# Attention: value tile 7 of every head in high and low parts instead of full fp32

**Trace summary.** How to read it: one execution, slowest core, us unless ns; L and a number is a source line. 1 busy time by engine, 2 the same in 40 slices (tenths; PEclk the granted TensorE clock), 3 DMA queues, 4 the chain that set the end, 5 groups by cost and what they waited for, 6 DMA issues and landing times.

```text
span 1725.0 us, 30537 instructions
## 1 busy us (share of the span) xinstructions
PE 1660.5 (96%) x9262; PEld 1368.8 (79%) x9262; DVE 1165.6 (68%) x2371; ACT 1105.1 (64%) x1684; POOL 949.1 (55%) x834
## 2 busy tenths in 40 slices
PE   7999999999999999999986999999999999999996
PEld 7987667767677777775665899999999999999992
DVE  6437777777777777778697666666665566556554
ACT  3222888778878878877586566665665566556544
POOL 2321888888888888886764343333434333343422
PEclk9999999999999999999997999999999999999998
DMA  8676211111111111112663997897987887788776
GB/s 242 191 219 198 55 50 50 49 49 49 49 49 49 49 49 49 49 49 62 228 238 111 296 276 220 252 268 208 280 240 192 230 260 216 213 247 240 188 194 218
DMA packets 103716, 276.88 MB, mean 161 GB/s; under 512 B 19833, under 2 KB 37625, under 8 KB 93625
## 3 DMA queue, kind: packets, MB, share of 16 engines
q1 hardware_dynamic: 78169, 213.29, 37.8%
q0 software_dynamic: 25440, 62.27, 17.3%
HBM read 194.75 MB, written 63.72 MB: 150 GB/s over the span
## 4 chain that ended last, share of the span: by engine, by line
PE 84%; DVE 6%; DMA 3%; issue 3%; POOL 2%; ACT 2%; SPq 0%; DVEq 0%; ACTq 0%; POOLq 0%
PE p_prj L91 25%; PE a_op L886 11%; PE a_mp L845 8%; PE a_sp L904 7%; PE p_at_ps L91 7%; PE p_logit_ps L91 6%; PE e_qp L91 5%; PE a_op L877 4%; PE p_ht_ps L2060 3%; PE e_vp L91 3%; PE p_at_ps L2083 2%; DVE part_max L763 2%; PE a_sp L908 1%; PE a_shared L863 1%; PE a_mp L848 1%
## 5 line engine op out<-in xcount | busy, mean ns | idle before, releaser
L713 POOL TENSOR_TENSOR prob_lo<-prob,prob_hi 128x1024 fp32r<-128x1024 f32 x217 | 465.6, 2167 | 123.7 <-DVE prob_hi L791 122.4
L763 DVE TENSOR_REDUCE part_max<-a_mp 128x1 f32<-128x512 f32 (+2 forms) x600 | 359.3, 609 | 70.8 <-PE a_mp L845 40.8
L1449 POOL DMA_INDIRECT acc_rows<-m_y_out,m_row_ids x108 | 175.5, 1625 | 412.5 <-ACT m_y_out L1618 387.6
L748 ACT ACTIVATE prob<-a_sp 128x1024 f32<-128x1024 f32 x320 | 293.8, 930 | 66.2 <-PE a_sp L908 36.0
L91 PE MATMUL p_prj<-m_w_hi,m_ht_hi 128*128 128x352 f32 x888 | 297.3, 335 | 1.8 <-DVE m_ht_lo L1858 1.4
L91 PE MATMUL p_prj<-m_w_lo,m_ht_hi 128*128 128x352 f32 x888 | 288.1, 324 | 0.0
L91 PE MATMUL p_prj<-m_w_hi,m_ht_lo 128*128 128x352 f32 x888 | 287.4, 324 | 0.0
L1882 DVE TENSOR_TENSOR m_w_lo<-m_w_raw,m_w_hi 128x704 fp32r<-128x704 f32 (+1 forms) x357 | 270.7, 797 | 23.5 <-ACT m_w_hi L1624 23.1
L1624 ACT ACTIVATE m_w_hi<-m_w_raw 128x704 fp32r<-128x704 f32 (+1 forms) x357 | 229.0, 713 | 19.4 <-PE p_prj L91 16.8
L1868 DVE TENSOR_TENSOR m_at_lo<-p_at_ps,m_at_hi 128x384 fp32r<-128x384 f32 x111 | 61.8, 556 | 253.0 <-ACT m_at_hi L1610 253.0
L735 ACT ACTIVATE prob_hi<-prob 128x1024 fp32r<-128x1024 f32 x216 | 203.2, 941 | 6.9
(11 more groups left out here) (315 smaller groups left out, 3367.5 us busy)
## 6 DMA issues: line engine op xcount, KB each, us to landing
m_w_raw<-wexp SPq DMA_DIRECT2D x51, 1408.0 KB
m_w_raw<-wexp SPq DMA_DIRECT2D x51, 768.0 KB
qk_parts<-rows SPq DMA_DIRECT2D x64, 256.0 KB, 3.2
multi<-qk_parts SPq DMA_DIRECT2D x42, 256.0 KB, 5.0
acc_rows<-p_zeros SPq DMA_DIRECT2D x2, 4352.0 KB, 18.6
v_head<-v_all SPq DMA_DIRECT2D x16, 520.0 KB, 3.0
k_stack<-qk_parts SPq DMA_DIRECT2D x21, 256.0 KB, 4.0
q_stack<-qk_parts SPq DMA_DIRECT2D x21, 256.0 KB, 6.2
```

The costliest lines, as they stand in the source:

```text
L713: nc.gpsimd.tensor_tensor(prob_lo[:, t % RING, :, c0:NB], prob[:, t % RING, :, c0:NB], f32(prob_hi[:, t % RING, :, c0:NB]), ALU.subtract). ...
L748: nc.scalar.activation(prob[:, t % RING, :, c0:NB], sp_[:, t % 2, :, c0:NB], ACT.Exp, scale=SCALE).then_inc(prob_ready, 1)
L763: nc.vector.reduce_max(part_max[:, qb, kb:kb + 1], mp[:, n % 2, 0:width], AX_X).then_inc(piece_done, 1)
L1449: nc.gpsimd.indirect_dma_start(acc_dram[sum_of(t)], bass.IndirectOffsetOnAxis(ap=row_id(t), axis=0), y_out[:, t % 4, :], None, compute_op= ...
```

**Starting point.**

| | us |
|---|---|
| time, median of 3 runs | 1728.47 (1725.71 to 1731.8) |
| span of the profiled execution | 1725.0 |
| PE busy | 1660.5 (96%) |
| VectorE (DVE) busy | 1165.6 (68%) |
| ScalarE (ACT) busy | 1105.1 (64%) |
| GpSimd (POOL) busy | 949.1 (55%) |
| attention, first to last value product | about 173 to 817 us of the span |

**Task.**

```python
def attn(x, W_qkv, W_proj):                     # on layernorm(x)
    q, k, v = split(x @ W_qkv.T)                # 16 heads, HD = 32
    attn = einsum('bhqd,bhkd->bhqk', q, k) * SCALE
    attn = where(causal, attn, -inf)
    probs = softmax(attn)
    out = einsum('bhqk,bhkd->bhqd', probs, v)
    return out @ W_proj.T
x = x + layernorm(attn(layernorm(x)))
x = x + layernorm(ffn(layernorm(x)))            # 16 experts, 6 for each token
```

**Modification.** Tile 7 (query block 2, key blocks 2 and 3, all 512 columns) leaves the set `WHOLE`. In heads 0 to 14 ScalarE makes its high part and GpSimd its low part; in the last head VectorE makes the low part. `LO_POOL` and the counts of the semaphores follow from the set.

```diff
--- before.py
+++ after.py
@@ -550,7 +550,7 @@
 FW = VW + 1
 
 
-WHOLE = {7, 17, 18}
+WHOLE = {17, 18}
 HI_DVE, HI_DVE_LAST = {2, 3, 9}, {1, 2, 3, 4, 5, 8, 9, 11, 13, 15, 19}
 LO_POOL, LO_POOL_LAST = set(range(NS)) - {0, 1, 10} - WHOLE, {0, 4, 8, 10, 11, 12, 16}
```

**Estimate beforehand.** TensorE was taken to bound attention: 0.80 us saved minus 0.56 us waiting leaves 0.24 us in about 14 heads (3.4 us), plus 0.8 us in the last, about 4 us: 1724.5 us, 8 in 10 between 1715.5 and 1732.

**Outcome.** The kernel now needs 1.2% more time.

| | before | after |
|---|---|---|
| time, median, us | 1727.25 (1725.71 to 1731.8) | 1748.86 (1748.04 to 1749.7) |
| runs | 4 | 4 |
| span of the profiled execution, us | 1725.0 | 1746.3 |
| PE / VectorE / ScalarE / GpSimd busy, us | 1660.5 / 1165.6 / 1105.1 / 949.1 | 1659.0 / 1209.4 / 1123.4 / 985.5 |

The changed kernel is slower: ratio 1.0125, 95% interval 1.0111 to 1.0138, 21.6 us. With the fourth run, the median of before is 1727.25 us. ScalarE and GpSimd are busier by about what they were given: 16 more casts of 1.06 us are 17.0 us (measured 18.3), and 15 more subtractions of 2.39 us are 35.9 us (measured 36.4). VectorE was given one subtraction, in the last head, and is 43.8 us busier. That is the number to follow up.

The account below looks back on a forecast made before the run.

Parts of the forecast that it names:

- TensorE bounds attention, and the change takes 0.80 us per head from it, 12.8 us in all: Attention, 39.5 of 40 us PE: tile 7's value products go from 1.72 to 0.92 us, 12.8 us over 16 heads.
- ScalarE's cast costs nothing: Attention: one 1.06 us cast per head on ScalarE, busy 31.8 of 40 us, was counted as nothing.
- the full gain: Attention: 0.80 us less PE per head, 12.8 us over 16 heads; the lower end of the predicted range.
- GpSimd's subtraction costs only a delay of 1.2 us handed down its own order: Tile 7's 2.39 us subtraction makes GpSimd run 1.2 us later from tile 9's subtraction through tile 16's.
- The gap of 1.16 us: GpSimd's only gap between the new subtraction's place and tile 16's subtraction, just before tile 9's.
- TensorE would wait 0.56 us for the low part of tile 16: Low part ready at 532.97, TensorE there at 532.41: a 0.56 us wait, leaving 0.24 us gain per steady head.
- The other side, by GpSimd's delay passing from head to head, 1736 us: Attention: in-order GpSimd waits cost 0.5 us a head beyond the saving, 1736 us; slower by over 0.3% had chance 0.13.

**Why the prediction was wrong: it moved work onto GpSimd and let VectorE's instructions keep their durations.**

The main cause: GpSimd's new subtraction of tile 7 closes the gap in which VectorE used to cast tile 9. VectorE's cast then waits for GpSimd's subtraction of tile 8 to end, and VectorE's subtraction of tile 10 for GpSimd's of tile 9. They take 2.56 and 2.71 us where they took 0.68 and 1.56. VectorE, with no idle time left there, hands its reductions on late, and TensorE waits for the banks that they free (17.3 us in some ten heads, 0.3 before). The period, from one head to the next, is 42.17 us instead of 40.84; over the 15 heads with this order, 15 x 1.33 = 20.0 us of the 21.6 measured. With only those two VectorE instructions written as a maximum over one element each, a form that GpSimd doesn't hold up (1.21 us each), and all of the new work in place, the kernel took 1715.24 us instead of 1748.86. The form gives the same values for the cast; for tile 10 it puts the whole value in place of the low part, so the output is wrong at the same amount of work.

- **TensorE bounds attention, and the change takes 0.80 us per head from it, 12.8 us in all: right for TensorE's work, but TensorE no longer sets the pace all through a head.** With the two instructions freed, the period of a head fell by 0.81 us against before, and the time from 1727.06 to 1715.24 us, by 11.8. In the changed kernel TensorE is busy 37.8 of 40 us where it was busy 39.5, and waits for VectorE.
- **ScalarE's cast costs nothing: right to within 1 us.** With the two VectorE instructions freed and this cast in, 11.8 of the full gain of 12.8 us was measured. With the cast and the split products in and the subtraction of tile 7 out, the kernel took 1720.78 us against 1727.52 before.
- **GpSimd's subtraction costs only a delay of 1.2 us handed down its own order: this step failed.** The prediction asked what GpSimd's lateness does to those who need its results, and not what GpSimd's being busy does to VectorE's instructions that run beside it. It was not that delay that cost the time: the subtraction lengthened two of VectorE's instructions, by 1.88 and 1.15 us in each head. The gap of 1.16 us was read as slack of GpSimd's. It was also the time in which VectorE's cast could run; the row that shows the gap names that cast as what ended it. The subtraction of tile 10 at 1.56 us, beside others of its size at 1.23, and GpSimd's sum of the turned output at 1.46 us, beside 0.47 elsewhere, were in the trace of the kernel before and showed the two engines holding each other up.
- **TensorE would wait 0.56 us for the low part of tile 16: it didn't.** In the changed kernel that part is ready at 544.92 and read at 545.81. With the two instructions freed it is ready at 525.29 and read at 525.67: 0.4 us to spare, no wait. The forecast delay of 1.2 us shrank on the way, since GpSimd's sum behind tile 9 took 0.48 us there instead of 1.46. In the changed kernel itself the sum still takes 1.45, but everything is later.
- **The other side, by GpSimd's delay passing from head to head, 1736 us: the right sign by the wrong mechanism.** GpSimd still stood idle 3.8 us ahead of tile 2 in each head of the changed kernel (4.3 before), so no delay passed on. With tile 12 multiplied whole in exchange for tile 7, GpSimd had no more to do than before the change, and the kernel took 1759.55 us. The place of the subtraction cost the time, not the sum of GpSimd's work.

The Trainium skill, page "SBUF — State Buffer", section "Who interferes with whom", has the rule that the prediction left out: a VectorE cast can take the port pair that it shares with GpSimd, a VectorE operation with two SBUF inputs contends with a GpSimd instruction that reads SBUF, one of the two is fully blocked until the other ends, and a reduction on this chip never contends. The traces agree: 0.68 against 2.56 us for the cast, 1.23 against 2.71 us for the subtraction, 1.21 us for the cast's values by a reduction beside running subtractions.

Removing one of the two collisions is not worth half: the period fell by 0.64 us with the cast freed, and by 2.14 with both. With the cast alone in the free form the kernel took 1744.9 us: VectorE came sooner to tile 10, had more of GpSimd's subtraction ahead of it, and its own stretched from 2.71 to 3.19 us. With the cast moved to ScalarE the kernel took 1744.19 us: VectorE's subtraction still took 2.5 or 2.9 us, the latter where GpSimd's sum went ahead of it, and VectorE stood idle for ScalarE's high part of tile 10.

VectorE's stretch from the reduction ahead of the cast to the row maxima accounts for the periods: 9.91 us before, 11.29 changed (+1.38, period +1.33), 10.62 with the cast alone in the free form (+0.71, period +0.69), 9.13 with both (-0.78, period -0.81). The kernel with tile 12 whole is no exception: its stretch is 11.27, and the 0.80 us by which its period exceeds the changed kernel's match the price of one more whole tile on TensorE, behind the stretch.

What stays open: how much of the loss each collision makes alone. The changed kernel with only tile 10's instruction in the free form was not run. Freeing both also shortened GpSimd's sum from 1.45 to 0.48 us, and what that alone is worth was not measured. And both repairs together leave tile 10's low part wrong, so a kernel that computes the reference and keeps the 12 us was not shown.

**What to carry to other kernels.**

Before work goes to GpSimd, lay its new busy time over VectorE's timeline and look for VectorE instructions that read two SBUF tensors, or cast from SBUF to SBUF: each that begins beside a GpSimd operation is to be priced at that operation's rest plus about its own time (here 2.01 + 0.55 us for a cast of 0.68, 1.62 + 1.09 for a subtraction of 1.23). A gap on GpSimd is not free room if a VectorE instruction runs in it. And an instruction that takes longer than others of its size (1.56 beside 1.23 us, 1.46 beside 0.47) is a wait that no idle column shows: look there before the change, with the spread of durations of each group.

**What the runs showed of the hardware that was not expected.**

- A held-up instruction shows as a longer one: the cast's row has 2.56 us and no idle time before it. That is why VectorE's busy time rose by 43.8 us with hardly any new work: 15 x (1.88 + 1.15) is 45.4.
- A maximum over one element each, used as a cast, took 1.21 us for 128x1024 beside running GpSimd subtractions, in every head; the plain cast took 0.68 us without and 2.56 us with them. A form that is slower than the undisturbed cast is faster than the disturbed one.
- Reductions of 128x512 that read PSUM took 690 ns on average before the change and 689 ns after, whatever GpSimd did.
- The instruction that begins first does not always go first. With tile 9's cast on ScalarE, VectorE's subtraction of tile 10 began at 525.62 and was held up by GpSimd's subtraction; GpSimd's sum began at 527.00 and took its usual 0.45 us ahead of it. In 8 of the 15 heads VectorE went first instead, and the sum took 1.43 us or more.
- It goes both ways: GpSimd's sum of 128x128 took 0.45 to 0.48 us alone and 1.43 to 1.46 us behind a VectorE subtraction of tile 10.
